# The next pass's first key projections moved among this pass's merges, key norms taken by ScalarE, in a gated delta-net kernel

## The chip, the cores and the metric

The kernel runs on one NeuronCore of a Trainium2 chip. The metric is the device time of one execution in microseconds. TensorE (PE) multiplies matrices, VectorE (DVE), ScalarE (ACT) and GpSimd (POOL) work element by element, and SyncE (SP) issues the DMAs. Each engine works through its own list in order; semaphores are the only ties between the lists.

## The reference

The input x (4 batches x 512 tokens x 512 channels, float32) passes through three residual blocks: a gated delta net, a cross attention, and a feed-forward net with 8-bit rounding. The change touches the first only:

```
q, k, v = silu(causal_conv4(ln(x) @ W_qkv.T))       # 16 key heads, 32 value heads, 128 wide
q, k    = q / |q|, k / |k|                          # per token and head
beta    = sigmoid(b);  decay = exp(-exp(A_log) * softplus(a + dt_bias))
S       = S * decay;  delta = (v - k.S) * beta;  S = S + k (x) delta;  o = q.S   # token after token
y       = rmsnorm(o * silu(z)) * norm_w;  out = y @ W_out.T
```

## The kernel before

`prepare` makes the normalised, transposed x (`xT_scratch`) and the gate scalars, `delta_net` computes the block above, `cross_and_ffn` the other two blocks. `delta_net` works in 32 passes: 4 batches x 8 groups, each group with 2 key heads and 4 value heads. In a pass the 512 tokens are 4 chunks of 128. The recurrence of a chunk is turned into a triangular system: `eliminate` on GpSimd inverts its 32x32 diagonal blocks in 31 steps of two operations, and `lower_32`, `merge_32`, `level_64` on TensorE merge these to 64 and 128 with small matmuls, each followed by copies on ScalarE (Y32, T32, Y64, X64). After that, chunk after chunk, TensorE does `solve`, `state_update`, `within` and `from_state` (twice), and VectorE and ScalarE turn each result into the next operand (`decayed`, `new_state`, `rest`; `solved`, `query_state`). `gated` multiplies a chunk's output with silu(z), `square_y` sums its squares, `normalised` (GpSimd) scales it, `y_to_channels` (yT) transposes it, `y_by_channel` copies it to SBUF on ScalarE, and `output` multiplies it with W_out and waits for that copy.

A projection n of a pass is four matmuls of 512 columns, `projection(it, n)`: 0 and 1 keys, 2 and 3 queries (together pk 0 to 3), 4 to 7 values (pv). Behind it come `last_tap` on ScalarE, `conv` (the three other taps) on VectorE, tanh on ScalarE and `silu` on VectorE. The pk of the next pass (`nxt`) are computed in this pass, between the steps of the recurrence, so that TensorE has work while VectorE and ScalarE prepare its operands. The same holds for the decay exponents (D), the products k.k (kk) and the sums of the keys' squares (kn). `to_tokens` transposes values (tv) and keys (tk); `sums` adds squares over the 128 channels with matmuls of a single column (kn, qn).

Work order is written out by hand, one list per engine, in `body`. What TensorE writes to the five shared PSUM banks A follows the list `BODY` (line 239): each unit takes the next bank and `fill` makes TensorE wait until the bank's earlier unit was read. `conv` (line 942), `gated` (1056), `square_y` (793), `y_by_channel` (805), `by_row` (993), `key_scales` (966), `masked` and `scaled` (1172, 1165) are the helpers named below. The weights of a pass come in four DMAs, issued by SyncE when the matmuls that read the old ones are done; xT (the whole of x for a batch) comes once in eight passes, then the key weights behind a wait for it (lines 410 to 420).

## Time and profile before

| | us |
|---|---|
| median of 3 runs (lowest, highest) | 3912.58 (3911.55, 3912.72) |
| the profiled execution | 3909.97 |
| its span | 3908.2 |
| TensorE busy | 3608.5 (92%) |
| VectorE busy | 2251.6 (58%) |
| GpSimd busy | 1746.6 (45%) |
| ScalarE busy | 1687.0 (43%) |
| mean granted TensorE clock | 0.944 |

### The profile page before, as it was taken

Reading aid. Unit: us, or ns where it says so; the run is one execution under the profiler, and the core shown is the slowest. Engines: PE = TensorE matmul, PEld = TensorE weight load, DVE = VectorE, ACT = ScalarE, POOL = GpSimd, SP = SyncE. Lnnn points to the kernel's source line nnn. Section 1 sums busy time; section 2 is a strip of 40 time slices with the busy share of each in tenths; the row PEclk is TensorE's granted clock in tenths of the full one; section 3 lists DMA queues with packets and bytes.
Section 4 is the critical chain, followed back from the end, with each engine's and each line's share of the span. In section 5 each row is a group of like instructions: output and inputs, shape, how many; then the busy total and the mean of one; then the engine's idle time right before and its main releaser. Section 6 shows DMA issues by size and latency. Waiting matters only on the chain. (4 is left out here: it accounts for less than half of the span.)

```text
span 3908.2 us, 64207 instructions
## 1 busy us (share of the span) xinstructions
PE 3608.5 (92%) x20310; PEld 2130.4 (55%) x20310; DVE 2251.6 (58%) x3883; ACT 1687.0 (43%) x4019; POOL 1746.6 (45%) x3100
## 2 busy tenths in 40 slices
PE   5899999989999999899999998999999973999897
PEld 4466666656665666566665665666566541333333
DVE  2455555555556555455555555555555545677776
ACT  2344444444444444344444444444444432454454
POOL 0455555545555555455555554555555520323331
PEclk9899999999999999999999999999999995888898
DMA  3111111112111111111111111111111114000000
GB/s 134 57 44 45 44 45 44 45 55 66 44 45 44 45 44 45 55 66 44 45 44 45 44 45 55 66 44 45 44 45 44 47 40 151 3 6 8 8 8 11
DMA packets 62310, 181.66 MB, mean 46 GB/s; under 512 B 7952, under 2 KB 8080, under 8 KB 51216
## 3 DMA queue, kind: packets, MB, share of 16 engines
q1 hardware_dynamic: 61968, 177.39, 12.6%
q8 instruction: 179, 2.93, 0.3%
q14 instruction: 163, 1.34, 0.1%
HBM read 164.79 MB, written 12.58 MB: 45 GB/s over the span
## 5 line engine op out<-in xcount | busy, mean ns | idle before, releaser
L466 PE MATMUL A<-xt,wqkv_sb 128*128 128x512 f32 x2048 | 953.3, 601 | 38.6 <-DMA wqkv_sb<-in_wqkv 38.6
L954 DVE SCALAR_TENSOR_TENSOR cv<-A,cw,cv 128x511 f32<-128x511 f32 (+2 forms) x768 | 573.6, 747 | 282.0 <-ACT cv L740 263.9
L466 PEld LDWEIGHTS A<-xt,wqkv_sb 128*128 128x128 f32 x2048 | 375.6, 192 | 392.1 <-issue 356.2
L1206 POOL TENSOR_TENSOR msy<-ssy,qeps 128x4 f32<-128x4 f32 x128 | 25.9, 202 | 1052.5 <-ACT junk L802 1052.5
L507 PE MATMUL A<-wz_sb,xt 128*128 128x512 f32 x1024 | 470.6, 608 | 7.8 <-DVE cv L954 7.8
L528 PE MATMUL A<-wout_sb,yT 128*128 128x512 f32 x1024 | 457.0, 594 | 0.0
L1186 POOL TENSOR_TENSOR Xd<-As,Xs 128x126 f32<-128x126 f32 (+22 forms) x992 | 377.2, 380 | 88.2 <-DVE As L989 15.4
L1189 POOL TENSOR_TENSOR Xs<-Xs,Xd 128x126 f32<-128x126 f32 (+22 forms) x992 | 379.7, 383 | 77.7
L507 PEld LDWEIGHTS A<-wz_sb,xt 128*128 128x128 f32 x1024 | 199.7, 198 | 246.9 <-issue 246.9
L740 ACT ACTIVATE cv<-A,cw 128x512 f32<-128x512 f32 x256 | 175.4, 685 | 301.3 <-PE A L466 283.7
L528 PEld LDWEIGHTS A<-wout_sb,yT 128*128 128x128 f32 x1024 | 187.7, 191 | 200.1 <-issue 200.1
L761 ACT ACTIVATE zt<-A 128x512 f32<-128x512 f32 x128 | 75.9, 593 | 485.2 <-PE A L507 485.2
L1693 POOL TENSOR_TENSOR Pb<-Pb,rsum 128x512 f32<-128x512 f32 x128 | 133.2, 1041 | 329.5 <-DVE rsum L1742 329.5
L754 ACT ACTIVATE th<-cv 128x512 f32<-128x512 f32 x256 | 162.1, 633 | 268.3 <-DVE cv L954 267.1
L1004 DVE SCALAR_TENSOR_TENSOR zs<-zt,A 128x512 f32<-128x512 f32 x128 | 87.7, 685 | 303.6 <-ACT zt L761 303.6
L802 ACT ACTIVATE junk<-y 128x128 bf16<-128x128 f32 x512 | 151.7, 301 | 241.4 <-DVE y L1067 208.3
L1033 DVE TENSOR_TENSOR b_xacc<-A,b_xacc 128x512 f32<-128x512 f32 x128 | 88.3, 690 | 246.5 <-PE A L528 246.5
L1169 POOL TENSOR_TENSOR E<-E,br 128x512 f32<-128x512 f32 x128 | 129.2, 1041 | 193.2 <-DVE br L975 193.2
L1162 POOL TENSOR_TENSOR gle<-con,cur 128x512 f32<-128x512 f32 x128 | 144.0, 1146 | 85.4 <-PE A L477 85.4
L1604 ACT ACTIVATE Pb<-pS,nmax 128x512 f32<-128x512 f32 x128 | 88.2, 689 | 186.4 <-DVE nmax L1737 185.5
L1501 PE MATMUL pS<-ctxs,qn 64*128 64x512 f32 x256 | 163.7, 725 | 4.1 <-DVE qn L1728 4.1
L1175 POOL TENSOR_TENSOR E<-E,con 128x512 f32<-128x512 f32 x128 | 166.4, 1321 | 0.0
(189 smaller groups left out, 6606.0 us busy)
## 6 DMA issues: line engine op xcount, KB each, us to landing
wqkv_sb<-in_wqkv SPq DMA_DIRECT2D x64, 1024.0 KB, 6.3
wz_sb<-in_wz SPq DMA_DIRECT2D x32, 1024.0 KB, 4.8
wout_sb<-in_wout SPq DMA_DIRECT2D x32, 1024.0 KB, 4.9
wn<-in_w SPq DMA_DIRECT2D x8, 1024.0 KB, 5.1
a_x<-in_x SPq DMA_DIRECT2D x4, 1024.0 KB, 5.2
xT_scratch<-xts SPq DMA_DIRECT2D x4, 1024.0 KB, 3.9
xt<-xT_scratch SPq DMA_DIRECT2D x4, 1024.0 KB, 4.9
b_xacc<-in_x SPq DMA_DIRECT2D x4, 1024.0 KB, 5.2
```

The lines of the kernel that those rows point to most:

```text
L466: last = pe.matmul(slot(kind, m)[:, :], wqkv_sb[:, k, n * P:(n + 1) * P], xt[:, k, :], start=(k == 0), stop=(k == HC - 1))
L507: last = pe.matmul(slot("z", c)[:, :], xt[:, k, c * P:(c + 1) * P], wz_sb[:, k, :], start=(k == 0), stop=(k == HC - 1))
L528: last = pe.matmul(slot("out", c)[:, :], yT[:, c % 2, h, :], wout_sb[:, h, :], start=(h == 0), stop=(h == HG - 1))
L740: act.activation(cv[:, n % 4, :], slot(kind, m)[:, :], ACT.Copy, scale=cw[:, par, n, 3:4])\
L754: act.activation(th[:, n % 2, :], cv[:, n % 4, :], ACT.Tanh, scale=0.5)\
L802: act.activation(junk[:, m % 4, :], y[:, c % 2, h, :], ACT.Square, accum_out=ssy[:, c, h:h + 1])\
L954: ins = dve.scalar_tensor_tensor(o, slot(kind, m)[:, 0:T - j], cw[:, par, n, TAPS - 1 - j:TAPS - j], o, ALU.mult, ALU.add)
L1162: pool.tensor_tensor(gle[:, c % 2, :, :], le, per_head(cur[:, par, GLOG, c, :]), ALU.mult)\
L1175: pool.tensor_tensor(E[:, c, :, :], E[:, c, :, :], le, ALU.mult).then_inc(sem("Em"), 1)
L1186: pool.tensor_tensor(product, As[:, j + 1:BLK, j].unsqueeze(2).to_broadcast(shape), Xs[:, j, 0:width].unsqueeze(1).to_broadcast(shape), AL ...
L1189: pool.tensor_tensor(Xs[:, j + 1:BLK, 0:width], Xs[:, j + 1:BLK, 0:width], product, ALU.subtract)\
L1501: pe.matmul(pS[u % 2][:, :], qn[rows, j * P:(j + 1) * P], ctxs[rows, :], start=True, stop=True)\
```

## The change

Key projections 0 and 1 of the next pass move from the recurrence to the merges, whole instead of in halves. The keys are transposed right there (tk joins the units of the next pass, `ktm` gets a second buffer), and ScalarE squares the transposed rows with an accumulator (`ssk`), so that the kn sums on TensorE go. `gate_z(3)` moves ahead of projection 7, `lower_32` and the qn sums come after it. Exponents and kk come earlier in the recurrence, the queries' projections (2, 3) later, and `output(0)` is split into halves around `state_update(2)`. The lists of the other engines follow; on VectorE `gated(3)` now comes behind `conv(nxt, 3)`. SyncE loads the key weights ahead of xT and of cw, and TensorE waits for cw as well. The core of the diff (eight columns of indentation taken off the inner lines):

```diff
 BODY = [("z", 0, "av"), ("z", 1, "av"), ("pv", 0, "av"), ("pv", 1, "av"), ("z", 2, "av"), ("pv", 2, "av"), ("tv", 0, "v"),
-("pv", 3, "av"), ("tv", 1, "v"), ("tv", 2, "v"), ("tk", 0, "v"), ("tk", 1, "v"), ("tv", 3, "v"),
-("qn", 0, "v"), ("qk", 0, "v"), ("qk", 1, "v"), ("z", 3, "av"),
-("pk", 0, "av"), ("pk", 1, "av"), ("D", 0, "a"), ("D", 1, "a"), ("yT", 0, "a"), ("D", 2, "a"), ("D", 3, "a"),
-("kn", 0, "v"), ("kk", 0, "v"), ("kk", 1, "v"), ("pk", 2, "av"), ("yT", 1, "a"), ("pk", 3, "av"),
-("out", 0, "v"), ("yT", 2, "a"), ("out", 1, "v"), ("yT", 3, "a"), ("out", 2, "v"), ("out", 3, "v")]
-NEXT = ("pk", "D", "kn", "kk")
-BANK = [u % 5 for u in range(len(BODY) - 1)] + [2]
+("z", 3, "av"), ("tv", 1, "v"), ("pv", 3, "av"), ("tv", 2, "v"), ("qn", 0, "v"), ("pk", 0, "av"), ("tv", 3, "v"),
+("pk", 1, "av"), ("qk", 0, "v"), ("tk", 0, "v"), ("qk", 1, "v"), ("tk", 1, "v"),
+("D", 0, "a"), ("D", 1, "a"), ("D", 2, "a"), ("D", 3, "a"), ("kk", 0, "v"), ("kk", 1, "v"), ("pk", 2, "av"),
+("yT", 0, "a"), ("out", 0, "v"), ("yT", 1, "a"), ("pk", 3, "av"), ("yT", 2, "a"), ("out", 1, "v"), ("out", 2, "v"),
+("yT", 3, "a"), ("out", 3, "v")]
+NEXT = ("pk", "D", "tk", "kk")
+BANK = [u % 5 for u in range(len(BODY))]
...
         b, g = divmod(i, G)
-        if b > 0 and g == 0:
-            passed(i - 1, "z", NC - 1)
-            sp.dma_start(xt[:, :, :].rearrange("p a n -> p (a n)"), xT_dram[b]).then_inc(sem("xt_in"), 16)
         if i > 0:
             passed(i - 1, "pk", 3)
+        sp.dma_start(columns(0, 2 * KG), from_columns(g, 0, 2 * KG)).then_inc(sem("wk_in"), 16)
+        if b > 0 and g == 0:
+            passed(i - 1, "pv", HG - 1)
+            sp.dma_start(xt[:, :, :].rearrange("p a n -> p (a n)"), xT_dram[b]).then_inc(sem("xt_in"), 16)
         if i > 1:
             was_read(sp, "v", i - 2, "pv", HG - 1)
-        sp.dma_start(cw[:, i % 2, :, :].rearrange("p a n -> p (a n)"), convw[g]).then_inc(sem("cw_in"), 16)
         if g == 0:
             sp.wait_ge(sem("xt_in"), 16 * (b + 1))
-        sp.dma_start(columns(0, 2 * KG), from_columns(g, 0, 2 * KG)).then_inc(sem("wk_in"), 16)
+        sp.dma_start(cw[:, i % 2, :, :].rearrange("p a n -> p (a n)"), convw[g]).then_inc(sem("cw_in"), 16)
...
             if m == 0:
+                if key:
+                    at(pe, "cw_in", it, 16, 16)
...
-        lower_32(it)
         projection(it, 6, every)
         to_tokens(it, par, "tv", 0)
+        gate_z(it, 3)
+        to_tokens(it, par, "tv", 1)
+        projection(it, 7, every)
+        to_tokens(it, par, "tv", 2)
+        lower_32(it)
+        sums(it)
         merge_32(it)
-        projection(it, 7, every)
-        to_tokens(it, par, "tv", 1)
+        if not last:
+            projection(nxt, 0, every)
         level_64(it, 0)
-        to_tokens(it, par, "tv", 2)
-        to_tokens(it, par, "tk", 0)
-        to_tokens(it, par, "tk", 1)
+        to_tokens(it, par, "tv", 3)
+        if not last:
+            projection(nxt, 1, every)
         level_64(it, 1)
-        to_tokens(it, par, "tv", 3)
-        sums(it, "qn", "square_q")
         products(it, par, "qk", 0)
+        if not last:
+            to_tokens(nxt, par2, "tk", 0)
         level_64(it, 2)
         products(it, par, "qk", 1)
-        gate_z(it, 3)
-
-        at(pe, "X64", it, 2, 2)
+        if not last:
+            to_tokens(nxt, par2, "tk", 1)
+
+        at(pe, "X64", it, 2, 1)
         was_read(pe, "v", it, "tv", HG - 1)
         solve(it, 0)
         if not last:
-            projection(nxt, 0, front)
-        state_update(it, 0)
-        if not last:
-            projection(nxt, 0, back)
+            exponents(nxt, 0)
+            exponents(nxt, 1)
+        at(pe, "X64", it, 2, 2)
+        state_update(it, par, 0)
+        if not last:
+            exponents(nxt, 2)
+            exponents(nxt, 3)
         was_read(pe, "v", it, "qk", 1)
         within(it, 0)
-        if not last:
-            projection(nxt, 1, front)
         from_state(it, par, 1, 0)
         if not last:
-            projection(nxt, 1, back)
+            products(nxt, par2, "kk", 0)
         from_state(it, par, 1, 1)
         solve(it, 1)
         if not last:
-            exponents(nxt, 0)
-            exponents(nxt, 1)
-        state_update(it, 1)
+            products(nxt, par2, "kk", 1)
+        state_update(it, par, 1)
+        if not last:
+            projection(nxt, 2, front)
         within(it, 1)
         y_to_channels(it, 0)
-        if not last:
-            exponents(nxt, 2)
-            exponents(nxt, 3)
         from_state(it, par, 2, 0)
         if not last:
-            sums(nxt, "kn", "square_k")
+            projection(nxt, 2, back)
         from_state(it, par, 2, 1)
         solve(it, 2)
-        if not last:
-            products(nxt, 1 - par, "kk", 0)
-        state_update(it, 2)
-        if not last:
-            products(nxt, 1 - par, "kk", 1)
+        output(it, 0, front)
+        state_update(it, par, 2)
+        output(it, 0, back)
         within(it, 2)
-        if not last:
-            projection(nxt, 2, front)
         y_to_channels(it, 1)
-        if not last:
-            projection(nxt, 2, back)
         from_state(it, par, 3, 0)
         if not last:
             projection(nxt, 3, front)
...
             projection(nxt, 3, back)
         within(it, 3)
-        output(it, 0)
         y_to_channels(it, 2)
         output(it, 1)
+        output(it, 2)
         y_to_channels(it, 3)
-        output(it, 2)
         output(it, 3)
...
 
-    def squares_of_keys(it, par, first=False):
-
-        if not first:
-            filled(act, it - 1, "qn", 0)
-        for n in range(KG):
-            at(act, "silu_k", it, 2 * KG, n + 1)
-            act.activation(sq[:, n, :], kqT[:, par, 0, n, :], ACT.Square).then_inc(sem("square_k"), 1)
+    def squares_of_keys(it, par, n):
+
+        was_read(act, "v", it, "tk", n)
+        for c in range(NC):
+            m = NC * n + c
+            at(act, "square_k", it, KG * NC, max(m - 3, 0))
+            act.activation(junk_k[:, m % 4, :], ktm[:, par, n, c, :], ACT.Square, accum_out=ssk[:, par, c, n:n + 1])\
...
+        last_tap(it, par, 6)
+        tanh_of_sum(it, 6)
+        tanh_of_z(it, 3)
         at(act, "Td", it, 1, 1)
         for i in range(2):
             act.activation(T64[i * BLK:(i + 1) * BLK, :, i * BLK:(i + 1) * BLK],
                            Td[i * BLK:(i + 1) * BLK, :, :], ACT.Copy)
+        last_tap(it, par, 7)
         for c2 in range(2):
             at(act, "Y32_full", it, 2, c2 + 1)
             for o in (32, 96):
                 ins = act.activation(Yc[o:o + 32, pair(c2), :, 0:32], levels[o:o + 32, pair(c2), :, 0:32],
                                      ACT.Copy, scale=-1.0)
             ins.then_inc(sem("Y32"), 1)
-        at(act, "Xd", it, 1, 1)
-        for i in range(P // BLK):
-            ins = act.activation(diagonal(Xm, i), Xd[i * BLK:(i + 1) * BLK, :, :], ACT.Copy)
-        ins.then_inc(sem("Xm"), 1)
-        last_tap(it, par, 6)
+        tanh_of_sum(it, 7)
         for c2 in range(2):
             at(act, "T32_full", it, 2, c2 + 1)
             act.activation(blocks(T64, c2)[32:64, :, :, 0:32], levels[32:64, pair(c2), :, 0:32], ACT.Copy)
@@ -869,54 +875,55 @@
                 ins = act.activation(Xm[o:o + 32, pair(c2), :, o + 32:o + 64],
                                      levels[o:o + 32, pair(c2), :, 32:64], ACT.Copy)
...
+            last_tap(nxt, par2, 1)
         at(act, "Y64_full", it, 2, 2)
         act.activation(Yc[64:128, pair(1), :, :], levels[64:128, pair(1), :, :], ACT.Copy, scale=-1.0)\
             .then_inc(sem("Y64"), 1)
         at(act, "X64_full", it, 2, 1)
         act.activation(Xm[0:64, pair(0), :, 64:128], levels[0:64, pair(0), :, :], ACT.Copy)\
             .then_inc(sem("X64"), 1)
+        if not last:
+            tanh_of_sum(nxt, 1)
+            squares_of_keys(nxt, par2, 0)
         at(act, "X64_full", it, 2, 2)
         act.activation(Xm[0:64, pair(1), :, 64:128], levels[0:64, pair(1), :, :], ACT.Copy)\
             .then_inc(sem("X64"), 1)
-        tanh_of_z(it, 3)
 
         solved(it, 0)
         if not last:
-            last_tap(nxt, par2, 0)
+            squares_of_keys(nxt, par2, 1)
+            for c in range(NC):
+                exponential(nxt, c)
         square_y(it, 0)
-        if not last:
-            tanh_of_sum(nxt, 0)
-            last_tap(nxt, par2, 1)
         query_state(it, par, 1)
         solved(it, 1)
         if not last:
-            exponential(nxt, 0)
-            exponential(nxt, 1)
-            tanh_of_sum(nxt, 1)
+            diagonal_blocks(nxt)
         y_by_channel(it, 0)
-        if not last:
-            squares_of_keys(nxt, par2)
-            exponential(nxt, 2)
-            exponential(nxt, 3)
         square_y(it, 1)
+        if not last:
+            last_tap(nxt, par2, 2)
         query_state(it, par, 2)
         solved(it, 2)
+        if not last:
+            tanh_of_sum(nxt, 2)
         square_y(it, 2)
         y_by_channel(it, 1)
-        if not last:
-            last_tap(nxt, par2, 2)
-            diagonal_blocks(nxt)
         query_state(it, par, 3)
         solved(it, 3)
         if not last:
...
 
-        filled(dve, it, "kn", 0)
-        dve.tensor_scalar(ssm[:, par, :, :].rearrange("p c g -> p (c g)"), slot("kn", 0)[:, 0:NC * KG],
-                          4e-24, None, ALU.max).then_inc(free("v", "kn"), 1)
-        was_read(dve, "v", it, "kn", 0)
+        at(dve, "square_k", it, KG * NC, KG * NC)
+        dve.tensor_scalar(ssm[:, par, :, :], ssk[:, par, :, :], 4e-24, None, ALU.max).then_inc(sem("ssm"), 1)
...
         gate(it, 2)
         conv(it, par, 6)
         values(it, par, 0)
         silu(it, par, 6)
+        gate(it, 3)
+        values(it, par, 1)
         conv(it, par, 7)
-        values(it, par, 1)
+        values(it, par, 2)
         silu(it, par, 7)
-        values(it, par, 2)
-        key_rows(it, 0)
-        key_rows(it, 1)
+        query_guard(it, par)
+        if not last:
+            conv(nxt, par2, 0)
         values(it, par, 3)
-        query_guard(it, par)
+        if not last:
+            silu(nxt, par2, 0)
+            conv(nxt, par2, 1)
         attention(it, "qk", 0)
+        if not last:
+            silu(nxt, par2, 1)
+            key_rows(nxt, par2, 0)
         attention(it, "qk", 1)
-        gate(it, 3)
+        if not last:
+            key_rows(nxt, par2, 1)
 
         decayed(it, par, 0)
         new_state(it, par, 0)
+        if not last:
+            key_scales(nxt, par2)
         gated(it, 0)
-        if not last:
-            conv(nxt, par2, 0)
         rest(it, par, 1)
         if not last:
-            silu(nxt, par2, 0)
+            attention(nxt, "kk", 0)
         decayed(it, par, 1)
         if not last:
-            conv(nxt, par2, 1)
+            attention(nxt, "kk", 1)
         new_state(it, par, 1)
-        if not last:
-            silu(nxt, par2, 1)
         gated(it, 1)
         rest(it, par, 2)
         if not last:
-            key_scales(nxt, par2)
+            by_block(nxt)
         decayed(it, par, 2)
+        if not last:
+            conv(nxt, par2, 2)
         new_state(it, par, 2)
         gated(it, 2)
         if not last:
-            attention(nxt, "kk", 0)
-            attention(nxt, "kk", 1)
+            silu(nxt, par2, 2)
         rest(it, par, 3)
-        if not last:
-            conv(nxt, par2, 2)
-            by_block(nxt)
-            silu(nxt, par2, 2)
+        add_output(it, 0)
+        if not last:
+            conv(nxt, par2, 3)
         gated(it, 3)
         if not last:
-            conv(nxt, par2, 3)
             silu(nxt, par2, 3)
-        for c in range(NC):
+        for c in range(1, NC):
             add_output(it, c)
...
     scales(0, 0)
-    for c in range(NC):
-        masked(0, c)
     for j in range(BLK - 1):
         eliminate(0, j)
 
     def body(it, par, last):
         nxt, par2 = it + 1, 1 - par
+        for c in range(NC):
+            masked(it, c)
         if not last:
             gates(nxt, par2)
-            masked_gates(nxt, par2, 0)
-            masked_gates(nxt, par2, 1)
-        normalised(it, par, 0)
-        if not last:
-            masked_gates(nxt, par2, 2)
-            masked_gates(nxt, par2, 3)
+            for c in range(NC):
+                masked_gates(nxt, par2, c)
             for c in range(NC):
                 scaled(nxt, par2, c)
+        normalised(it, par, 0)
+        if not last:
+            scales(nxt, par2)
         normalised(it, par, 1)
         if not last:
-            scales(nxt, par2)
-            masked(nxt, 0)
-            masked(nxt, 1)
+            for j in range(7):
+                eliminate(nxt, j)
         normalised(it, par, 2)
         if not last:
-            for j in range(6):
+            for j in range(7, 14):
                 eliminate(nxt, j)
```

The prologue does the same for pass 0: both `to_tokens(0, 0, "tk", n)` and `key_rows` behind the first two projections, `sums` for kn gone, and the masks left to the first body.

## Rows read from the trace of the kernel before

**Rows 1.** The page: its span, and busy time by engine.

```profile
span 3908.2 us, 64207 instructions
PE 3608.5 (92%) x20310; PEld 2130.4 (55%) x20310; DVE 2251.6 (58%) x3883; ACT 1687.0 (43%) x4019; POOL 1746.6 (45%) x3100
```

**Rows 2.** Windows, 31 passes: stretch, length, busy (instructions), granted clock, DMA, GB/s.

```profile
1152.70:1246.09 93.39, 91.65 (x565) 56.32 (x564) 54.44 (x89) 42.56 (x105) 49.17 (x91) 1.00 0.13 46
1246.09:1342.80 96.71, 94.95 (x565) 58.62 (x564) 54.26 (x88) 42.66 (x105) 49.09 (x91) 0.96 0.13 45
...
1532.84:1637.96 105.12, 94.24 (x565) 57.48 (x564) 54.43 (x88) 42.55 (x105) 49.16 (x91) 0.95 0.14 51
1637.96:1733.05 95.09, 93.34 (x565) 57.79 (x564) 54.26 (x89) 42.66 (x105) 49.08 (x91) 0.98 0.21 68
...
sum 2976.78, PE 2894.32 PEld 1786.54 DVE 1684.64 ACT 1319.89 POOL 1520.03; mean PE 93.37 PEld 57.63 DVE 54.34 ACT 42.58 POOL 49.03
```

**Rows 3.** Windows, the end of the merges in one pass.

```profile
1720.00:1724.00 4.00, 4.00 (x23) 3.38 (x22) 1.73 (x2) 0.59 (x1) 0.00 (x0) 0.57 0.00 0
```

**Rows 4.** TensorE's waits, whole run: us in total, times, longest.

```profile
PE L L548 <- DVE Ad L996: 39.1, 32, 6.4
PE A L466 <- DMA wqkv_sb<-in_wqkv: 38.6, 4, 11.2
...
PE A L518 <- DVE vT L963: 16.6, 32, 0.6
...
PE A L536 <- POOL yn L1215: 5.1, 30, 0.2
```

**Rows 5.** Timeline of TensorE, a plain pass: start, length, instruction.

```profile
1216.35 1.20 PE L548 MATMUL L<-Ad,NTm 32*32 32x32 f32 x64 [1.01 <-DVE Ad L996]
...
1258.36 1.84 PE L487 MATMUL A<-con,sq 128*128 128x1 f32 x16
1260.07 1.11 PE L602 MATMUL O<-S,kqT 128*128 128x256 f32 x4
```

**Rows 6.** Timeline of TensorE, the end of a pass.

```profile
1762.85 1.05 PE L628 MATMUL O<-dP,D 128*128 128x128 f32 x8
1763.74 3.60 PE L528 MATMUL A<-wout_sb,yT 128*128 128x512 f32 x8
1767.17 0.60 PE L536 MATMUL A<-con,yn 128*128 128x128 f32 x4
1767.61 3.60 PE L528 MATMUL A<-wout_sb,yT 128*128 128x512 f32 x8
1771.05 0.60 PE L536 MATMUL A<-con,yn 128*128 128x128 f32 x4
```

**Rows 7.** Timeline of ScalarE, the same stretch.

```profile
1763.05 0.69 ACT L740 ACTIVATE cv<-A,cw 128x512 f32<-128x512 f32 x1 [0.24 <-PE A L466]
1765.53 0.31 ACT L802 ACTIVATE junk<-y 128x128 bf16<-128x128 f32 x1 [1.79 <-DVE y L1067]
...
1766.62 0.19 ACT L802 ACTIVATION_READ_ACCUMULATOR junk<-y 128x1 f32 x1
1767.68 0.63 ACT L754 ACTIVATE th<-cv 128x512 f32<-128x512 f32 x1 [0.87 <-DVE cv L954]
1768.21 0.67 ACT L808 ACTIVATE yT<-A,nws 128x512 f32<-128x512 f32 x1
1771.68 0.69 ACT L808 ACTIVATE yT<-A,nws 128x512 f32<-128x512 f32 x1 [2.80 <-PE A L536]
```

**Rows 8.** Timeline of VectorE, the same stretch.

```profile
1764.00 0.69 DVE L1064 TENSOR_TENSOR y<-O,qs 128x512 f32<-128x512 f32 x1 [0.41 <-PE O L628]
...
1765.33 2.31 DVE L954 SCALAR_TENSOR_TENSOR cv<-A,cw,cv 128x511 f32<-128x511 f32 x3
```

**Rows 9.** DMAs of tile cw, then of tile xt.

```profile
DMA to landing us min/median/max: 1.5/4.6/4.8
...
DMA to landing us min/median/max: 4.7/4.9/4.9
```

More of the change, by code:

```diff
@@ L486, in sums @@
                         o = c * KG + n
[L487 to L488 removed]
+                        last = pe.matmul(slot("qn", 0)[:, o:o + 1], sq[:, n, c * P:(c + 1) * P], ones, start=True, stop=True)
+                last.then_inc(full("qn"), 1)
             def products(it, par, kind, c2, first=False):
@@ L632, in _ @@
                 projection(0, n, every, True)
+            for n in range(KG):
+                to_tokens(0, 0, "tk", n, True)
             for c in range(NC):
                 exponents(0, c, True)
-            sums(0, "kn", "square_k", True)
             for c2 in range(2):
@@ L871, in body @@
                     ins.then_inc(sem("T32"), 1)
-                tanh_of_sum(it, 6)
-                last_tap(it, par, 7)
+                at(act, "Xd", it, 1, 1)
+                for i in range(P // BLK):
+                    ins = act.activation(diagonal(Xm, i), Xd[i * BLK:(i + 1) * BLK, :, :], ACT.Copy)
+                ins.then_inc(sem("Xm"), 1)
+                if not last:
+                    last_tap(nxt, par2, 0)
                 at(act, "Xm", it, 1, 1)
@@ L1071, in _ @@
                 silu(0, 0, n)
+            for n in range(KG):
+                key_rows(0, 0, n)
             key_scales(0, 0)
```

73 lines of the change are left out of this document (37 added, 36 removed).

## The prediction

> **What bounds the kernel now.** I read the page first: TensorE is busy for 3608.5 us of a span of 3908.2, no other engine for more than 58% [rows 1]. Only TensorE's own time and its few waits count, so next I read the windows laid from one `gated(0)` to the next: 31 passes take 2976.78 us, 96.0 on average [rows 2]. They are of three lengths. A plain pass at full clock takes 93.39 us and TensorE is busy for 91.65 of it; another takes 96.71 with a mean granted clock of 0.96; where the batch changes it is 105.12. Of the 27 plain passes between the first and the last, 12 are like the first kind, 14 like the second, and one lies between them at 95.09. So falls of the clock from 2.4 to 1.2 GHz cost 3.3 us where they happen, 14 x 3.3 + 1.7 = 48 us, and about 2.6 us in each of three boundary passes: 56 us in all. The fall stands behind the short matmuls of the merges and `qn`'s one-column sums: 1720 to 1724 us has a mean clock of 0.57 [rows 3]. Third, the waits of TensorE, whole run: 39.1 us for `by_row`'s transpose ahead of `lower_32` (32 times, the longest 6.4 in the first pass), 38.6 for wqkv (the first 11.2, then three at 9.1), 16.6 for the values' silu ahead of `to_tokens`, 5.1 for yn [rows 4]. There is nothing else to win without removing TensorE work or clock falls.
>
> **What the change removes.** The key norms no longer cost TensorE anything. `sums` for kn is 16 records from 1258.36 to the next instruction at 1260.07, 1.71 us [rows 5], in 31 passes and once ahead of the loop: 32 x 1.71 = 54.7 us. The key transposes stay, a pass earlier. `lower_32` moves behind pv2, tv0, z3, tv1, pv3 and tv2: three groups of 3.4 us and three of transposes, some 11 us, while `by_row` moves by one silu and GpSimd has 17 elimination steps left behind `normalised(3)` where it had 25. So the 39.1 us go. tv3 now stands behind a whole next projection, so its 16.6 us go, and yT1 has `output(0)` ahead of it, 5.1 us. Together 115.5 us. If GpSimd's cover were short by the full old amount, 39.1 of it would stay.
>
> **The batch boundary.** Before, xT is loaded behind z3, then the key weights behind it. Now the key weights come a pass early, xT is issued at pv3's end, and the only thing behind it is cw, for which TensorE newly waits (queued behind that wait is its whole program). xT lands in 4.9 us, cw between 1.5 and 4.8 [rows 9]; cw is alone in the queue here, wv and wz come after it, so I take 1.5, with 0.3 for the two issues: 6.7 us. Ahead of the wait stand tv2 (0.44, like yT), `lower_32` (1.1, from its 1.20 [rows 5]), the sums (1.71) and `merge_32` (taken like `lower_32`, an estimate): 4.4 us. 2.3 us of wait are left of 9.1; three times 6.8 is 20.4 us, or 10.5 with cw at 4.8. The Trainium skill, DMA: Bandwidth & Descriptors, Where the ~2 µs actually goes, puts some 2 us of completion on every DMA; by that the gain would be 18.9, and the 1.5 in the trace says it can be less. At the start the key weights are issued beside xT instead of behind it, but the first conv needs nws, whose DMA comes last, so I count nothing.
>
> **What it adds, at the end of each pass.** This is the step I think decides. Before, `gated(3)` comes ahead of `conv(nxt, 3)` on VectorE; now it comes behind. ScalarE is in order: `last_tap(3)`, `square_y(3)`, tanh, and only then the copies yT2 and yT3. And `output(0)`, which filled TensorE between `within(3)` and yT2, has been moved up. Chain from pk3's last matmul to yT2 copied: 0.20 to the tap and 0.69 for it [rows 7], three taps of conv 2.31 [rows 8], `gated(3)` to the first square 1.53 (1764.00 to 1765.53), four squares 1.28 (to 1766.81), tanh 0.53 (1767.68 to 1768.21), copy 0.67 [rows 7, 8]: 7.21 us. TensorE has meanwhile `within(3)` 0.89 and yT2 and `output(1)` 3.88 (1767.17 to 1771.05) [rows 6], 4.77. `output(2)` needs that copy: 2.44 us of wait in 31 passes, 75.6 us. Then yT3 and `output(3)` stand next to each other where `output(2)` was between them: the copy starts 0.63 after the transposes (1771.05 to 1771.68) and takes 0.69 [rows 7], of which the transposes themselves cover 0.44 (1767.17 to 1767.61) [rows 6]: 0.88 us in 32 passes, 28.2 us. Had VectorE's order been left, the first would be nothing; at worst it is the 7.21 less `within` alone, 6.3.
>
> **What it adds in the merges and the recurrence.** `to_tokens(nxt, tk, 1)` needs silu 1 of the next keys: behind pk1 that is tap 0.69, conv 2.31, `attention(qk, 0)` and a silu. The nearest row is the old silu wait ahead of tv3, 16.6 us in 32 [rows 4]; I take 0.5 x 31 = 15.5, between 0 and 31 (1.0 each). In the recurrence two state updates now have only `kk` or exponents between solve and update; walking VectorE's list I find decayed values ready within 0.1 of being wanted: 3 us, bounds 0 and 31. The eight new squares with accumulators, 1.28 for four [rows 7], stand on ScalarE between `solved` and the exponentials, where by my walk through the lists some 5 us pass before `attention(nxt, kk, 0)`; they cost nothing unless they delay the scales: cover gone, 1.3 a pass at most. GpSimd's four masks move to the body's start, where it used to eliminate; its next need is `D(0)`, 30 us later. `normalised(0)` now waits for four `scaled`, and by the same walk is ready 2 us before yT0 wants it; its cover gone, a microsecond or two a pass.
>
> **Sum.** Gone: 115.5 + 20.4 = 135.9. Added: 75.6 + 28.2 + 15.5 + 3.1 = 122.4. Net 13.5 us faster, if the clock costs what it did (below). The profiled run took 3909.97 us (its span 3908.2 and 1.8 around it) and the median of the runs shown is 3912.58, 2.6 above it. 3909.97 - 13.5 + 2.6 = 3899 us. Own range of this case 3880 to 3918.
>
> **The clock** is the loosest term. The one-column sums of qn stay, now squeezed between `lower_32` and `merge_32`, 4 us of nearly no columns, but with whole projections around; and each pass gets a new idle stretch of 2.4 us. I take one short fall a pass, 1.7 us as in the pass of 95.09 [rows 2], 53 us, about the 56 of now. The Trainium skill (TensorE: Matmul & The Clock Gate, HAM oscillation — how this bites in real kernels) ties falls to long idle gaps. By it plain passes, whose longest wait is 1.1 us, should have none; 14 of 27 have one, so the trace speaks against it.
>
> **Rivals.**
> (A) Slower: the wait ahead of `output(2)` makes the clock fall in every pass, besides the fall at the sums, as at the boundaries, where 9.1 us of wait go with a fall. Price 1.7 us x 31 = 53: 3952 us. It eats the 13.5 us after 8 passes and shows as slower by 0.2% after 13. For it: idle and short work together; against it: 512-column matmuls on both sides of the wait. Chance 0.18.
> (B) The clock stays up: the stretch of short matmuls that it falls behind is cut up by two projections. 45 of the 56 us go: 3854 us. For it: pv3 and pk0 with their 512 columns stand close before and behind; against it: `lower_32`, sums and `merge_32` are now adjacent. Chance 0.18. The skill's rule above would say the same, of 2.4 us gaps.
> (C) The merges' chain: ScalarE's copies for `merge_32` and the 64-levels now stand behind `last_tap(7)`, tanh 7 and the diagonal copies, and TensorE waits there about 1 us a pass: +31, 3930 us; slower from 0.7 a pass. Against it: 3.4 us of pk0 and again of pk1 lie between the levels. Chance 0.13.
> (D) The end of the pass doesn't wait: something I misread lets yT2 be copied earlier, and 75.6 us more are won: 3823 us. Chance 0.05. What is left, 0.46, is the forecast, with small mishaps of either sign.
>
> **How the numbers follow.** Range 3856 to 3950: it takes in B nearly and A nearly, and leaves out D. A measurement of this kernel can tell about 0.2%, 7.8 us. The forecast's own case is past that on the faster side in half of its weight, with its 5 us beyond the line against some 15 us of spread in the small terms: 0.25 faster, 0.14 within, 0.07 slower. B and D are faster, 0.23; A is slower but for its low end, 0.16 and 0.02; C is 0.03 within, 0.10 slower. Faster 0.48, same 0.19, slower 0.33.
>
> **What would show it.** Right: waits of TensorE list `output` behind ScalarE's yT copy, near 100 us in some 63 waits, and no wait of `lower_32`; TensorE's boundary wait names cw (or xT) at 2 to 3 us; the L487 group halves from 1024 to 512 records; plain passes at full clock take 94 us, half a microsecond more than now. Wrong: a clean pass under 92, which would mean that the end doesn't wait; falls in both places of one pass (A); none (B); waits of `merge_32` or `level_64` for ScalarE (C).

## The result: slower by 0.7%

| | before | after |
|---|---|---|
| median, us (lowest, highest) | 3912.65 (3911.55, 3914.96) | 3939.27 (3937.39, 3946.67) |
| ratio, 95% interval | | 1.0071 [1.0053, 1.0088] |
| profiled execution, us | 3909.97 | 3937.39 |

The time lies in the range, but on the other side of no change: 13.5 us faster was forecast, and it is 27 us slower. The page of the changed kernel, span and busy time by engine, as in [rows 1]:

```profile
span 3935.6 us, 63390 instructions
PE 3593.0 (91%) x19798; PEld 2063.9 (52%) x19798; DVE 2207.1 (56%) x3884; ACT 1733.1 (44%) x4467; POOL 1705.7 (43%) x3100
```

TensorE has 512 records fewer, those of kn, and is busy for 15.5 us less; the span grew all the same. TensorE's waits, to be laid beside [rows 4]:

```profile
PE A L533 <- ACT yT L813: 96.8, 63, 2.5
...
PE L L569 <- issue: 19.2, 13, 2.5
...
PE A L468 <- DMA cw<-in_convw: 9.0, 1, 9.0
...
PE A L522 <- DVE kqT L970: 5.1, 3, 3.0
```

The waits of `lower_32`, of tv3 and of yT1 are gone. In their place `output` waits for the copy yT in 63 places, as forecast (103.8 us in 63). The one wait named after cw is at the start of the block; none of the three boundaries names it, though the prediction had set this as a sign of being right. Windows of the changed kernel from one `gated(0)` to the next, as in [rows 2]:

```profile
1549.08:1649.70 100.62, 95.03 (x550) 56.38 (x549) 52.66 (x89) 44.02 (x119) 47.71 (x92) 0.95 0.14 53
1649.70:1745.80 96.10, 92.25 (x550) 55.05 (x549) 52.87 (x89) 44.11 (x119) 47.80 (x92) 0.98 0.19 67
...
1843.94:1938.09 94.15, 90.56 (x550) 54.48 (x549) 53.04 (x89) 44.12 (x119) 47.81 (x92) 1.00 0.12 46
1938.09:2036.26 98.17, 93.91 (x550) 55.83 (x549) 52.65 (x88) 44.01 (x119) 47.70 (x92) 0.97 0.12 44
...
sum 3009.10, PE 2879.08 PEld 1723.07 DVE 1632.17 ACT 1358.99 POOL 1475.61; mean PE 92.87 PEld 55.58 DVE 52.65 ACT 43.84 POOL 47.60
```

The first row is a boundary. Of the 27 plain passes only two run at full clock, 94.15 and 94.27; 15 take 95.9 to 96.6, nine 97.9 to 98.5 and one 100.60. Before, 12 of 27 ran at full clock. The pass of 98.17 holds both places where the clock falls. Its TensorE timeline, and the granted clock in two short windows of it:

```profile
1969.40 5.40 PE L533 MATMUL A<-wout_sb,yT 128*128 128x512 f32 x8 [2.17 <-ACT yT L813]
...
2009.56 1.95 PE L489 MATMUL A<-con,sq 128*128 128x1 f32 x16
...
2014.09 5.37 PE L468 MATMUL A<-xt,wqkv_sb 128*128 128x512 f32 x8 [0.16 <-issue]
```

```profile
1970.00:1974.00 4.00, 4.00 (x7) 1.65 (x6) 0.10 (x1) 0.00 (x0) 3.53 (x7) 0.58 0.00 0
...
2014.00:2018.00 4.00, 3.91 (x5) 1.65 (x6) 0.00 (x0) 3.59 (x7) 0.00 (x0) 0.57 0.21 88
```

`output(2)`, the eight records behind the new wait, takes 5.40 us, and 3.70 in the pass of 94.15; pk0, which stands behind `lower_32`, the sums and `merge_32`, takes 5.37 against 3.67. One such fall costs 1.7 us. The waits also list 13 of `merge_32` (L569) put down to "issue": for three boundaries and ten plain passes TensorE stands still there, waiting for nothing that the profile shows.

Where the 27.4 us between the two spans went, by windows:

| us | forecast | measured |
|---|---|---|
| start, up to the first `gated(0)` | -8.1 | -3.9 |
| 27 plain passes, as at full clock | 27 x 0.47 = +12.7 | 27 x 0.76 = +20.6 |
| 27 plain passes, clock (TensorE busy beyond that) | about 0 | 46.0 to 62.4 = +16.4 |
| 27 plain passes, idle beyond that | 0 | +9.9 |
| three boundaries | 3 x (0.47 - 6.8) = -19 | 316.5 to 302.2 = -14.3 |
| last pass, and all behind it | +1 | -1.3 |

The boundary passes hold clock as well: TensorE is busy in the three for 8.8 us beyond full clock before and for 15.6 after. With the plain passes the clock cost 54.8 us before and 78.0 after, 23.2 more. Without that the change would be about 4 us slower, not 13.5 faster.

### The profile page after: what moved, and what is told of

Same layout as the page of the kernel before. It is cut to its first block and busy times, and to the rows that moved or that the text cites. A ratio compares the mean times of both kernels' runs of the same rounds, so it can differ in the third digit from the quotient of the medians.

```text
span 3935.6 us, 63390 instructions
## 1 busy us (share of the span) xinstructions
PE 3593.0 (91%) x19798; PEld 2063.9 (52%) x19798; DVE 2207.1 (56%) x3884; ACT 1733.1 (44%) x4467; POOL 1705.7 (43%) x3100
## 5 line engine op out<-in xcount | busy, mean ns | idle before, releaser
L468 PE MATMUL A<-xt,wqkv_sb 128*128 128x512 f32 x2048 | 973.6, 618 | 12.7 <-DMA cw<-in_convw 9.0
L468 PEld LDWEIGHTS A<-xt,wqkv_sb 128*128 128x128 f32 x2048 | 396.5, 199 | 433.6 <-issue 427.6
L533 PE MATMUL A<-wout_sb,yT 128*128 128x512 f32 x1024 | 504.3, 633 | 96.8 <-ACT yT L813 96.8
L509 PE MATMUL A<-wz_sb,xt 128*128 128x512 f32 x1024 | 458.8, 596 | 13.5 <-DVE cv L961 7.8
L1202 POOL TENSOR_TENSOR Xs<-Xs,Xd 128x126 f32<-128x126 f32 (+22 forms) x992 | 369.6, 373 | 77.7
L1199 POOL TENSOR_TENSOR Xd<-As,Xs 128x126 f32<-128x126 f32 (+22 forms) x992 | 367.3, 370 | 78.9 <-DVE As L995 8.2
L509 PEld LDWEIGHTS A<-wz_sb,xt 128*128 128x128 f32 x1024 | 191.7, 191 | 249.4 <-issue 249.4
L1188 POOL TENSOR_TENSOR E<-E,con 128x512 f32<-128x512 f32 x128 | 158.3, 1269 | 43.7 <-issue 43.7
L634 PEld LDWEIGHTS O<-dP,D 128*128 128x128 f32 x1024 | 134.4, 192 | 61.9 <-issue 59.7
L813 ACT ACTIVATE yT<-A,nws 128x512 f32<-128x512 f32 x128 | 86.6, 677 | 175.0 <-PE A L542 175.0
```

What stands on the lines that cost most here:

```text
L468: last = pe.matmul(slot(kind, m)[:, :], wqkv_sb[:, k, n * P:(n + 1) * P], xt[:, k, :], start=(k == 0), stop=(k == HC - 1))
L509: last = pe.matmul(slot("z", c)[:, :], xt[:, k, c * P:(c + 1) * P], wz_sb[:, k, :], start=(k == 0), stop=(k == HC - 1))
L533: last = pe.matmul(slot("out", c)[:, :], yT[:, c % 2, h, :], wout_sb[:, h, :], start=(h == 0), stop=(h == HG - 1))
L1188: pool.tensor_tensor(E[:, c, :, :], E[:, c, :, :], le, ALU.mult).then_inc(sem("Em"), 1)
L1199: pool.tensor_tensor(product, As[:, j + 1:BLK, j].unsqueeze(2).to_broadcast(shape), Xs[:, j, 0:width].unsqueeze(1).to_broadcast(shape), AL ...
L1202: pool.tensor_tensor(Xs[:, j + 1:BLK, 0:width], Xs[:, j + 1:BLK, 0:width], product, ALU.subtract)\
```

## The experiments

The theory after the result: the waits at the end of a pass are where they were forecast, and the largest part of the miss is clock, from two separate causes. One is TensorE's idling ahead of `output(2)`; the other is `qn`'s one-column sums, now wedged between `lower_32` and `merge_32`. The rivals are that only idling counts, and that short matmuls bring the fall with or without sums. All ratios are to the kernel before, timed on the same chip beside each variant. The median of the kernel before lay between 3904 and 3913 us on the different chips, so a difference in us between two variants is uncertain by as much.

**The end of a pass.** Two edits of the changed kernel, each alone. a_gated:

```diff
+                gated(it, 3)
                 if not last:
                     conv(nxt, par2, 3)
-                gated(it, 3)
```

> The changed kernel with gated(3) back ahead of conv(nxt, 3) on VectorE, nothing else. Theory T: of what the changed kernel loses, 75 us is the 2.44 us wait of output(2) in 31 passes, and some 32 us more are the 17 falls of the clock, 1.9 us each, that stand right behind that wait (32 us after gated(0)). By T the wait shrinks to 1.26 us (tap 0.89, gated 1.53, conv 2.31 behind it, tanh 0.53, copy 0.67 less the 4.77 of cover give about 1.3), since the copy of yT2 still stands behind the tanh, and the falls there go: 37 + 32 = 69 us less than 3939, some 3870. Rival R (the falls are tied to the merges and only shifted in time): the wait shrinks, the number of falls stays near 34, 3902.

a_copy, on ScalarE:

```diff
                     last_tap(nxt, par2, 3)
+                y_by_channel(it, 2)
                 square_y(it, 3)
...
-                y_by_channel(it, 2)
                 y_by_channel(it, 3)
```

> The changed kernel with ScalarE's copy of yT2 ahead of square_y(3), nothing else. T: output(2) no longer waits; yT3 waits 0.3 for yn, output(3) still 0.8 for its copy; falls of the clock 32 us after gated(0) go. 66 + 32 = 98 us less than 3939, some 3841, below the kernel before. R: no falls go, 3873.

Measured: a_gated 3882.42 us, ratio 0.9939 [0.9919, 0.996]; a_copy 3891.85, 0.996 [0.9948, 0.9971]. Both are faster than the kernel before. TensorE's waits in a_gated, then in a_copy:

```profile
PE A L533 <- ACT yT L813: 63.7, 63, 1.4
```

```profile
PE A L542 <- POOL yn L1228: 29.1, 31, 1.0
PE A L533 <- ACT yT L813: 25.1, 32, 0.9
```

With VectorE's order put right, `output(2)` still waits, (63.7 - 25.1) / 31 = 1.2 us, since the copy also stands behind four squares. With the copy ahead of them the wait for it is gone, and the next one shows: the transposes yT3 wait 1.0 us for GpSimd. In a_gated no fall is left behind `output(2)`; those in the merges stay and grow, 21 of 27 plain passes have one and 15 of these a long one, where the changed kernel has 18 and 5. So a_gated came out 12 us above its expectation. a_copy missed its own by 51 us: the wait for GpSimd is 20 us of that (29.1 where 0.3 a pass was expected), and the clock most of the rest. 12 of its plain passes have a new fall, right behind two short waits with the four transposes between them:

```profile
1180.15 0.66 PE L542 MATMUL A<-con,yn 128*128 128x128 f32 x4 [0.95 <-POOL yn L1228]
1181.58 5.40 PE L533 MATMUL A<-wout_sb,yT 128*128 128x512 f32 x8 [0.78 <-ACT yT L813]
```

**Is it the idling?** a_fill fills the wait with useless work of the same length:

```diff
                     if c == 0:
                         at(pe, "wo_in", it, 16, 16)
+                    if c == 2:
+                        for h in range(3):
+                            pe.matmul(slot("out", c)[:, :], yT[:, 1, h, :], wout_sb[:, h, :], start=True, stop=True)
                     was_read(pe, "a", it, "yT", c)
```

> The changed kernel with three useless 512-column matmuls (a repeat of three of output(1)'s, into output(2)'s bank, which output(2) then overwrites) issued ahead of output(2)'s wait for the yT copy. They take 3 x 0.86 = 2.58 us where the engine idled 2.44, so a pass at full clock stays at 94.1 to 94.3. Theory: it is the idle time itself behind which the clock falls in some 17 passes, 32 us out of its cycle of whole slices; with the wait filled these falls go, those in the merges stay or become a few more: 3939 + 4 - 30 = about 3913, and nothing is left of the 2.44 us group for L533. Rival: the falls go with the short transposes and the place in the pass, whatever stands in the wait: they stay, about 3943.

Measured 3924.84 us, ratio 1.0038 [1.0025, 1.0051], 14 us less than the changed kernel. Two of its windows and its wait for yT:

```profile
286.23:382.07 95.84, 94.69 (x556) 56.16 (x555) 53.21 (x89) 44.15 (x119) 47.91 (x92) 0.98 0.13 46
382.07:478.50 96.43, 94.40 (x556) 56.52 (x555) 53.23 (x88) 44.04 (x119) 48.23 (x92) 0.98 0.12 45
```

```profile
PE A L536 <- ACT yT L816: 25.1, 32, 0.9
```

Doing more work in the same place made the kernel faster: all falls behind `output(2)`, 19 in the changed kernel, are gone, so it was the idling. But only one of the 27 plain passes is now at full clock: the merges have a fall in nearly all. Passes spared the first fall took the second instead, which ate about half of the gain expected (14 us came of 26).

**Is it the sums?** Three kernels. a_sums is the changed kernel with `lower_32` ahead of projection 7 and the sums early in the pass (BODY, `query_guard` and ScalarE's `last_tap(7)` follow):

```diff
                 projection(it, 4, every)
+                sums(it)
                 projection(it, 5, every)
...
                 to_tokens(it, par, "tv", 1)
+                lower_32(it)
                 projection(it, 7, every)
                 to_tokens(it, par, "tv", 2)
-                lower_32(it)
-                sums(it)
                 merge_32(it)
```

> The changed kernel with qn's one-column sums moved up between value projections 0 and 1, and lower_32 ahead of value projection 7 to keep the cover of its copies. TensorE has the same work. T2: the falls in the merges come from lower_32, the sums and merge_32 standing next to each other; apart, none is left there (17 plain falls of about 2 us and the boundaries' second half), the 17 behind output(2) stay: about 40 us less than 3939, 3899. Rival: the falls come from the blocks of 32 and 64 rows as a whole; then they stay, 3939.

Measured 3930.25 us, ratio 1.0061 [1.004, 1.0082]. A window and TensorE's waits:

```profile
383.36:478.91 95.55, 90.64 (x550) 54.50 (x549) 53.43 (x88) 44.13 (x119) 48.15 (x92) 1.00 0.13 45
```

```profile
PE A L533 <- ACT yT L813: 96.8, 63, 2.5
PE A L522 <- DVE kqT L970: 59.0, 58, 3.0
```

No plain pass has a fall in the merges any more; 20 of 27 are at full clock. Though the wait ahead of `output(2)` is the same as in the changed kernel, falls stand behind it in 9 of 31 passes only, not in 19; why is open. The time did not follow (3899 was expected), since the sums had also been cover: without them the key transposes wait for VectorE's silu, 59.0 us where it was 5.1, and a pass at full clock takes 95.55, or some 96.3 in the loop's other copy.

b_qn moves only the sums, in the kernel *before*:

```diff
                 projection(it, 4, every)
+                sums(it, "qn", "square_q")
                 projection(it, 5, every)
...
                 to_tokens(it, par, "tv", 3)
-                sums(it, "qn", "square_q")
                 products(it, par, "qk", 0)
```

> The kernel before with only the queries' sums moved from behind tv3 to between projections 4 and 5. Theory: the one-column sums in the run of short matmuls (tv2, tk0, tk1, level_64, tv3, sums, qk) are what the clock falls behind in half of the plain passes; with them gone the falls go, 45 to 50 us, and the sums stand ahead of lower_32, whose wait of 1.1 us they cover, up to 35 us more; against that level_64(2) loses its cover and may wait up to 1.7 us a pass. About 3830 to 3870, no falls in plain passes. Rival: the short matmuls without the sums are enough for the fall: falls stay, a clean pass is 92.3 to 93.4, the time 3870 to 3908.

Measured 3853.62 us, ratio 0.9872 [0.9837, 0.9907]. Two windows and the wait of `lower_32`:

```profile
190.10:283.23 93.13, 91.64 (x565) 56.32 (x564) 54.17 (x88) 42.62 (x105) 48.55 (x91) 1.00 0.13 46
283.23:376.37 93.14, 91.67 (x565) 56.32 (x564) 54.13 (x88) 42.74 (x105) 48.58 (x91) 1.00 0.13 47
```

```profile
PE L L548 <- DVE Ad L996: 29.1, 32, 4.5
```

All 27 plain passes are at full clock. The transposes, `level_64` and products that had stood with the sums still stand there, so short matmuls alone do not bring the fall and 16 records of one column among them do. The second part of the expectation failed: `lower_32` still waits 29.1 of 39.1 us, and its 10 us are nearly all that the cover gave.

b_2kn goes the other way, and does the keys' sums of the kernel before twice:

```diff
-                for c in range(NC):
+                for c in range(NC) if kind == "qn" else 2 * list(range(NC)):
```

> The kernel before with the keys' sums done twice, 16 useless one-column matmuls more in each pass. By the 1.71 us of the trace this costs 32 x 1.71 = 55 us if nothing waits beside them, and the clock adds or takes nothing: about 3963, ratio 1.014. Rival: they lie partly beside waits of TensorE (D, kk, state_update) and cost less than 40; or they bring new falls in the recurrence, 1.7 to 3.3 us a pass more, then 4015 to 4065.

Measured 4034.08 us, ratio 1.0329 [1.0293, 1.0365]: 129 us more, where the work by itself is 55. The kn sums stand between `from_state` matmuls in the recurrence, where the clock did not fall before. Two passes and a short window at the doubled sums:

```profile
196.99:294.88 97.89, 96.31 (x581) 60.95 (x580) 53.65 (x88) 42.54 (x105) 48.77 (x91) 0.97 0.12 44
...
392.94:492.58 99.64, 98.06 (x581) 62.12 (x580) 53.66 (x88) 42.54 (x105) 48.75 (x91) 0.95 0.12 43
```

```profile
1606.00:1613.00 7.00, 7.00 (x33) 6.64 (x33) 1.24 (x4) 1.35 (x5) 3.78 (x4) 0.54 0.00 0
```

None of the 27 plain passes is at full clock; their mean is 98.85 where it was 95.15, 3.7 us for 1.7 of work. TensorE is busy through the whole of that short window and the clock is at 0.54. In 23 of the 31 passes the clock falls at the doubled sums, and in none of them does the trace show any idling of TensorE in the 5 us ahead of the fall. This is the expectation's second rival (4015 to 4065), not its forecast.

**The batch boundary.** b_sp is the kernel before with only the loads in another order:

```diff
                 if i > 0:
                     passed(i - 1, "pk", 3)
+                sp.dma_start(columns(0, 2 * KG), from_columns(g, 0, 2 * KG)).then_inc(sem("wk_in"), 16)
...
                     sp.wait_ge(sem("xt_in"), 16 * (b + 1))
-                sp.dma_start(columns(0, 2 * KG), from_columns(g, 0, 2 * KG)).then_inc(sem("wk_in"), 16)
+                sp.dma_start(cw[:, i % 2, :, :].rearrange("p a n -> p (a n)"), convw[g]).then_inc(sem("cw_in"), 16)
```

> The kernel before with only the order of SyncE's loads changed: key weights ahead of xT, cw last behind the wait for xT, TensorE waiting for cw as well. Theory of the boundary: what bounds it is what lies behind xT in the queue, 4.8 us of key weights before, about 1.5 us of cw now; the wait of 9.1 us becomes about 5.9 (xT 4.9, cw 1.5, issues 0.3, less the stretch of work ahead), three times 3.2 = 10 us: about 0.9975 of the kernel before, and its three boundary waits name cw or xt. Rival: the wait ends with xT or with the solve's queue anyway, or cw takes its 4.6 us median: no change.

Measured 3902.62 us, ratio 0.9981 [0.9966, 0.9996]. A boundary pass, and the waits for cw (the first, 8.8, at the start):

```profile
762.37:864.74 102.37, 94.89 (x565) 57.77 (x564) 54.43 (x89) 42.54 (x105) 49.16 (x91) 0.97 0.14 52
```

```profile
PE A L468 <- DMA cw<-in_convw: 26.0, 4, 8.8
```

Each boundary wait is 5.7 us where it was 9.1, the expected 5.9 within 0.2, and names cw.

**Put together.** a_best joins gated(3) first, the early copy, a_sums and an `output(2)` in halves around the transposes yT3:

> All of it: gated(3) first, yT2's copy first, yT3 between the halves of output(2) so that its copy is covered, sums moved up. T and T2: no wait of output is left (3.2 us a pass, 98 us), nearly no fall in plain passes (some 70 us): 3939 - 98 - 70 = 3771 us, 0.96 of the kernel before. If the clock falls anyway (R) 3841.

Measured 3906.66 us, ratio 0.9998 [0.9983, 1.0013]. Its waits say why:

```profile
PE A L542 <- POOL yn L1229: 80.9, 31, 2.6
PE A L522 <- DVE kqT L971: 59.4, 58, 3.0
```

yT3 now comes earlier and finds GpSimd in its elimination steps, with `normalised(3)` queued behind them; the transposes wait as in a_sums. a_tail2 leaves the sums where they are and repairs GpSimd's order:

```diff
-                    for j in range(7, 14):
+                    for j in range(7, 12):
                         eliminate(nxt, j)
                 normalised(it, par, 3)
```

> The changed kernel with its end of a pass put right: gated(3) ahead of conv(nxt, 3), copy of yT2 ahead of the squares of chunk 3, output(2) in halves around the transposes yT3, and GpSimd normalising chunk 3 behind elimination step 11 instead of 13. The sums stay between lower_32 and merge_32. Theory: a clean pass loses 3.3 us of waits against 94.1, 90.9 to 91.1; the falls behind the end of the pass go, those behind the sums stay and are longer (two of three passes, 2 to 3 us): about 3840, between 3820 and 3865. Rival: the wait moves to GpSimd's yn again (it stood at 1.0 us a pass in the copy variant), then 3870 or above.

Measured 3828.4 us, ratio 0.9797 [0.9774, 0.982], within the 3820 to 3865 expected. Two passes, which alternate through the run:

```profile
186.85:281.68 94.83, 92.63 (x550) 55.67 (x549) 53.73 (x88) 44.16 (x119) 48.23 (x92) 0.96 0.13 46
281.68:374.10 92.42, 91.67 (x550) 55.09 (x549) 53.77 (x88) 44.28 (x119) 48.75 (x92) 0.98 0.13 47
```

No plain pass is at full clock: with hardly any idling left, the sums make it fall in every one. In every second pass it costs more, and there stands the third cause.

**The standstill in `merge_32`.** TensorE's waits in a_tail2, its timeline at one of them, and the windows of such a place and of the same place one pass on:

```profile
PE L L569 <- issue: 25.9, 15, 2.5
```

```profile
258.67 0.32 PE L569 MATMUL L<-Xd,As 32*32 32x32 f32 x3 [1.44 <-issue]
```

```profile
257.60:258.80 1.20, 0.13 (x3) 0.13 (x2) 0.00 (x0) 0.11 (x1) 0.00 (x0) 0.50 1.01 416
351.90:353.10 1.20, 1.17 (x2) 0.67 (x3) 0.00 (x0) 1.15 (x4) 0.00 (x0) 0.59 1.02 430
```

It falls in one of the two copies of the loop's body only, and while all DMA engines carry the pass's weights (share 1.01). a_late is a_tail2 with those loads a projection later:

```diff
                 if i > 0:
-                    passed(i - 1, "pv", HG - 1)
+                    passed(i, "pk", 0)
                 sp.dma_start(columns(2 * KG, QKV), from_columns(g, 2 * KG, QKV)).then_inc(sem("wv_in"), 16)
```

> The variant with the repaired end of a pass and the sums still between lower_32 and merge_32 (3828 us), with one edit: SyncE issues the value and z weights behind the next pass's pk0 instead of behind pv3, so that they are not being loaded during lower_32, the sums and merge_32. In that variant passes alternate, 95.06 and 92.42 us; in the long ones TensorE stands still for 1.4 to 1.7 us in the middle of merge_32, put down to 'issue', while the DMAs move some 420 GB/s, and the fall behind it lasts longer. Theory: it is the loads beside which TensorE's instructions arrive late; without them the still stand goes, all passes take 92.4, with the short fall at the sums kept: 15 x 2.6 = 40 us less, about 3788. Rival: it has to do with the long burst of small instructions at this place of the code alone; it stays in every second pass, 3828.

Measured 3796.82 us, ratio 0.973 [0.9706, 0.9754], 31.6 under a_tail2 (26 by the two ratios; 40 were expected). The same two passes:

```profile
189.46:281.72 92.26, 91.59 (x550) 55.23 (x549) 53.66 (x88) 44.12 (x119) 48.13 (x92) 0.98 0.13 47
281.72:373.94 92.22, 91.55 (x550) 55.27 (x549) 53.62 (x88) 44.24 (x119) 48.62 (x92) 0.98 0.13 47
```

All plain passes are alike now, and the waits of L569 are left at the three boundaries alone. So the loads are part of the cause: beside them a run of `lower_32`, sums and `merge_32`, some 180 records in 4 us, is held up. That it is the fetching of instructions that they delay fits the word "issue", and the trace bears on it, since it also lists the packets that carry instructions. In a_tail2, from 256 to 259 us:

```profile
q8 instruction: 1, 0.02, 2.2%
q14 instruction: 1, 0.01, 0.6%
```

In each of the 12 plain passes of a_tail2 with the standstill, such a packet starts 69.0 to 69.7 us behind `gated(0)` and another at 71.4 to 71.6, while TensorE stands still from 70.2 to at least 71.5. The other copy of the loop's body has no such packet between 65 and 71.8 us, and no standstill. In a_late the two packets come at 67.2 to 67.5 and 68.4 to 68.7, 2 to 3 us earlier, with no weights beside them, and nothing stands still. This explains why only one copy is hit. For which engine a packet is, the trace does not say, so the last step stays open.

**The best.** best2 is a_tail2 (without a_late's edit) with the early sums and `lower_32` ahead of projection 7 as in a_sums, and on ScalarE the Y32 and then the diagonal copies ahead of `last_tap(7)` and the T32 copies ahead of the last tanh; best3 normalises one step earlier still (`range(7, 11)`).

> The same end of a pass as in the variant with split output and earlier normalising, and the queries' sums up between projections 4 and 5 with lower_32 ahead of projection 7; the new waits that this brought (to_tokens waiting 1.3 us for VectorE's kqT in every merge) are answered by ScalarE's order: Y32 and T32 copies ahead of the diagonal copies and of tanh 7. Theory: no falls in plain passes, clean pass 91.0 to 91.5: about 3770, under 3800 in any case. Rival: the tk transposes still wait for silu, because it is VectorE and not ScalarE that is late (taps 2.31 each of conv 0 and conv 1): clean pass 92.5 or more, 3810 to 3830.

> The best variant so far with GpSimd normalising chunk 3 behind elimination step 10 instead of 11. The last wait of a pass, 0.57 us ahead of yT3 in 30 passes, goes: 17 us, about 3738, a clean pass 90.17, still no falls. Rival: normalised(3) itself is what is late (its input y comes from gated(3)), then nothing changes, 3755; or the elimination, one step less of which is now done in time, makes a wait ahead of lower_32, then above 3755.

Measured: best2 3754.68 us, ratio 0.9608 [0.9586, 0.963]; best3 3735.56, 0.957 [0.9537, 0.9603], 203.7 us under the changed kernel. A pass of best2, then two of best3:

```profile
277.82:368.56 90.74, 90.07 (x550) 54.45 (x549) 53.46 (x89) 44.46 (x119) 48.47 (x92) 1.00 0.13 48
```

```profile
187.38:277.48 90.10, 90.00 (x550) 54.46 (x549) 54.63 (x89) 44.38 (x119) 48.85 (x92) 1.00 0.13 48
...
728.18:826.52 98.34, 92.83 (x550) 55.54 (x549) 54.63 (x88) 44.38 (x119) 48.83 (x92) 0.97 0.15 55
```

TensorE is busy for 90.00 of 90.10 us, at full clock in all 27 plain passes; only the boundaries (98.34) still have a wait and a fall. So the change could be worth 4.3%, once what it left idle at the pass's end and wedged in the merges is put right; b_qn shows that 1.3% can be had without it, by moving the sums alone.

## Why the prediction was wrong, by its own steps

- **The clock (the step that failed, +23.2 of the 41 us missed).** The prediction took one short fall a pass, 1.7 us, 53 in all, "about the 56 of now". Measured 62.4 in the plain passes where it had been 46.0, and 15.6 in the boundary passes where it had been 8.8. The price of a short fall was right, their number was not: two causes, idling and sums, each bring falls, and 10 of 27 plain passes pay more than one short fall. Rival A had the mechanism and overstated it, as falls behind `output(2)` come in 19 passes, not 31. How the two are tied stays open: with the one gone the other came more often in a_fill, but less often in a_sums. (Before, 15 of the 27 plain passes had a fall, 14 long and the short one of 95.09; the prediction's paragraph on the clock counts 14.) The prediction priced the fall as a constant of the kernel, although it named both causes; b_qn shows that it was one movable group of instructions.
- **Not foreseen (+9.9).** The standstill in `merge_32` in ten plain passes. The prediction listed DMAs as times to landing only, and never asked what runs beside them.
- **The end of the pass.** 2.44 and 0.88 forecast, 2.45 and 0.78 in the pass at full clock (2.17 for the first in the loop's other copy). Right. "Had VectorE's order been left, the first would be nothing" was wrong: 1.2 us are left of it.
- **What was removed.** The waits of `lower_32`, tv3 and yT1 went, as forecast. The fall of TensorE's busy time in a pass at full clock is 1.1 us (91.65 to 90.56), not 1.71: behind each of the two new waits the matmuls take 3.70 where they take 3.60 without one, and some 0.4 of the difference is traced to no row.
- **A pass at full clock (+7.9).** 94 forecast, "half a microsecond more than now"; 94.15 and 94.27 measured, 0.76 more. TensorE idles 3.6 to 3.7 us in it where it was 1.7, 1.9 more for a forecast of 2.2; the miss is the busy time just named.
- **The merges.** 0.5 us a pass for silu ahead of the key transposes was too much: nothing in the passes, but 5.1 us ahead of the loop, where the transposes stand right behind their projections. That is as much as the start fell short by: it gave 3.9 and not 8.1. `merge_32` waits for no copy in the passes at full clock, so rival C did not happen.
- **The boundary.** 2.3 us of wait forecast; the trace shows 1.40, 2.44 and 1.63, inside `merge_32` and put down to "issue", not to cw. Each ends 0.2 to 0.3 us behind the landing of cw, so it is probably the wait for cw, but no run shows it. The second, and behind it a projection mostly at half clock:

```profile
1626.07 0.31 PE L569 MATMUL L<-Xd,As 32*32 32x32 f32 x3 [2.44 <-issue]
1626.48 6.42 PE L468 MATMUL A<-xt,wqkv_sb 128*128 128x512 f32 x8
```

pk0 takes 6.42 us there and 3.67 in a pass at full clock. The waits shrank by 6.7 to 7.7 us, 6.8 forecast. What was missed here, 4.7 us, is clock, 6.8 us more in the three passes together: the falls in the merges stayed although the wait shrank, and all three passes also have the fall behind `output(2)`.
- **The chances.** 0.33 stood on slower, and 3950 was the upper end of the range. What the forecast lacked is that its loosest term, 53 us, was four times its whole gain of 13.5; a likeliest case within 0.2% of no change would have been the honest reading.

## What to carry to other kernels

Price clock falls by their cause and place, not as a constant share: look at what stands ahead of each stretch with a low granted clock, and ask whether the change brings another such group or a wait among them. Matmuls with a single column belong between long projections, away from other short matmuls; and before moving them look at what they cover. When the bounding engine's wait is taken away at a pass's end, go through each helper engine's queue in turn, as here VectorE's, ScalarE's and then GpSimd's order each held the same transposes up; only all three together paid. And where a run of very short instructions stands, keep the big loads away from it.

## What the runs showed of the hardware

The clock falls without any idling: in b_2kn it stood at 0.54 through 7 us in which TensorE was busy throughout, and in 23 passes it fell with no idling in the 5 us before. It also falls behind 2.2 to 2.5 us of idling between long matmuls, but in 19 of 31 passes only (9 in a_sums); behind 1.2 us in none (a_gated); and behind 0.95 and 0.78 us with four transposes between, in 12 (a_copy). The two causes do not simply add: with the idling gone the falls at the sums came more often (a_fill, a_tail2), with the sums gone from the merges those behind the idling came less often (a_sums). A fall costs 1.7 us here in its short form, and 3.3 in most passes of the kernel before [rows 2].

Loads of weights at some 420 GB/s can hold TensorE up for 1.4 to 2.0 us in a run of very small matmuls, though no semaphore ties them (a_tail2); issued a projection later they did not (a_late). Packets of instructions came 2 to 3 us later beside the loads.

The Trainium skill (TensorE: Matmul & The Clock Gate, HAM oscillation — how this bites in real kernels) ties falls to long idle gaps. The falls behind `output(2)` agree with it in kind, 19 with a gap of 2.2 to 2.5 us and none with it filled, though the prediction read the rule as letting gaps of 2.4 us pass; those at the sums, in a_late in every plain pass with no wait of TensorE over 0.6 us, do not.
